# First token tile prepared inside the state-space steps; V of tile 1 and channel 1's transposes moved into channel 0

**Profiler page.** One profiled execution on the slowest core, in us unless ns is written; L12 is line 12 of the kernel. 1 busy time (PEld: TensorE's weight loads), 2 busy tenths in 40 slices (PEclk: granted clock), 3 DMA queues, 4 the chain that ended last, 5 costly groups with the idle time before them and its releaser, 6 DMA issues.

```text
span 263.8 us, 5096 instructions; the slowest of 8 cores (261.8 to 263.8 us)
## 1 busy us (share of the span) xinstructions
PE 183.4 (70%) x1972; PEld 96.6 (37%) x1972; DVE 202.3 (77%) x347; ACT 162.8 (62%) x243; POOL 159.0 (60%) x254
## 2 busy tenths in 40 slices
PE   0003039557469998699859999269599876989781
PEld 0001016435434454344426545035345332444340
DVE  4899997998561587965787866997877887698973
ACT  2895456859520059988577593376707898587630
POOL 3668995659300788765758874487821675573500
PEclk9999999979658999999989999958979997999998
DMA  5896991000070375600036757000000000010011
GB/s 128 255 337 221 350 322 43 2 2 5 5 183 0 123 198 149 170 2 0 0 119 201 194 155 210 1 1 2 0 0 0 2 0 1 0 40 2 0 63 56
DMA packets 7654, 23.38 MB, mean 89 GB/s; under 512 B 1600, under 2 KB 1728, under 8 KB 6464
## 3 DMA queue, kind: packets, MB, share of 16 engines
q1 hardware_dynamic: 7632, 23.08, 29.0%
HBM read 19.67 MB, written 1.05 MB: 79 GB/s over the span
## 4 chain that ended last, share of the span: by engine, by line
PE 34%; POOL 21%; DVE 18%; ACT 14%; issue 11%; DMA 1%; POOLq 0%; DVEq 0%; ACTq 0%
PE ps L892 10%; PE ps L1734 3%; PE ps L1723 3%; PE ps L926 3%; ACT w L147 3%; PE ps L915 3%; PE ps L984 2%; PE ps L398 2%; ACT w L411 2%; PE ps L369 2%; ACT slot L169 1%; POOL f_u3b L1678 1%; DVE ps L638 1%; DVE w L641 1%; PE ps L943 1%
## 5 line engine op out<-in xcount | busy, mean ns | idle before, releaser
L892 PE MATMUL ps<-wi,xT 128*128 128x512 f32 x96 | 45.1, 621 | 0.0
L1734 PE MATMUL ps<-w,wi 128*128 128x512 f16 x128 | 29.0, 379 | 2.2 <-ACT f_gate L1772 1.3
L169 ACT ACTIVATE slot<-slot,w_inv 128x2048 f32<-128x2048 f32 x12 | 23.6, 1996 | 9.6 <-DVE w_inv L165 9.6
L892 PEld LDWEIGHTS ps<-wi,xT 128*128 128x128 f32 x96 | 18.5, 200 | 21.1 <-issue 21.0
L1678 POOL TENSOR_TENSOR f_u3b<-f_vb,wi 128x512 f32<-128x512 f32 x15 | 19.2, 1289 | 11.7 <-ACT f_q3b L1753 6.8
L398 PE MATMUL ps<-w 128*32 128x32 f32 x512 | 12.6, 215 | 11.8 <-POOL first_of_third L536 7.1
L1109 ACT ACTIVATE PT<-ps 128x1024 f32<-128x1024 f32 x16 | 15.5, 1021 | 7.8 <-PE ps L1005 7.8
L1198 DVE TENSOR_REDUCE mneg<-ps 128x4 f16<-128x1024 f32 x16 | 18.7, 1212 | 1.1 <-PE ps L943 1.1
L1734 PEld LDWEIGHTS ps<-w,wi 128*128 128x128 f16 x128 | 12.2, 98 | 17.4 <-ACT f_gate L1772 1.8
L369 PE MATMUL ps<-va,mats 128*128 128x256 f32 x16 | 6.9, 538 | 16.6 <-DVE va L609 16.6
L398 PEld LDWEIGHTS ps<-w 128*32 128x32 f32 x512 | 11.3, 126 | 15.9 <-issue 14.7
(11 more groups left out here) (253 smaller groups left out, 541.7 us busy)
## 6 DMA issues: line engine op xcount, KB each, us to landing
slot<-L_ffn_w SPq DMA_DIRECT2D x12, 1024.0 KB, 8.4
wi<-L_attn_W_in SPq DMA_DIRECT2D x4, 768.0 KB, 8.5
f_re<-w SPq DMA_DIRECT2D x4, 288.0 KB, 2.7
f_im<-w SPq DMA_DIRECT2D x4, 288.0 KB, 3.1
wo<-L_attn_W_out SPq DMA_DIRECT2D x1, 1024.0 KB, 6.1
wi<-L_ffn_g SPq DMA_DIRECT2D x1, 1024.0 KB, 10.8
out<-X SPq DMA_DIRECT2D x4, 256.0 KB, 2.0
small<-s4d_c SPq DMA_DIRECT2D x1, 512.0 KB, 4.4
```

The lines of the kernel that those rows point to most:

```text
L169: act.activation(self.piece(i), self.piece(i), ACT.Tanh, scale=self.inv[:, w:w + 1]).then_inc(self.squashed, 1)
L892: ins = pe.matmul(ps[:, bank, :], xT[:, k, tok], wi[:, k, cols], start=(k == 0), stop=(k == KD - 1))
L1734: ins = pe.matmul(ps[:, 2 * i + j % 2, :], qT[:, t, i, k, :], wT[:, k, 512 * j:512 * j + 512], start=(k == 0), stop=(k == KD - 1))
```

**Old kernel.**

| | before |
|---|---|
| median of 3 runs | 267.38 us |
| profiled execution | 265.9 us |
| its span, slowest core | 263.8 us |
| spans of the 8 cores | 261.8 to 263.8 us |
| TensorE busy | 183.4 us (70%) |
| VectorE busy | 202.3 us (77%) |
| ScalarE busy | 162.8 us (62%) |
| GpSimd busy | 159.0 us (60%) |
| projections (L892), 96 records | 45.1 us, 621 ns each |
| chain that ended last, by engine | PE 34%, POOL 21%, DVE 18%, ACT 14%, issue 11% |

**Task.**

```python
K = dtA[:, :, None] * jnp.arange(512)                  # state space: 256 tokens, 64 states, 512 positions
h = 2 * jnp.einsum('chn,hnl->chl', Cm, jnp.exp(K)).real  # (16, 256, 512): the tokens of 16 channels

Xn = (h - mu) * rsqrt(var + 1e-5) * ln_w + ln_b        # attention, 16 heads of 32
Q, K, V = split(Xn @ W_in, 3)                          # W_in (512, 1536)
Q, K = rope(Q), rope(K)                                # first 16 of each 32, in pairs
out = softmax(Q @ K.T / sqrt(32)) @ V @ W_out + h
h = layernorm(h + out)

# feed-forward with ternary weights: the scale of each weight is mean(|w|)
wq = round(tanh(w / (s + 1e-8))) * arctanh(s)
h = layernorm(h + (silu(xq @ w1q.T) * (xq @ w2q.T)) quantised @ w3q.T)
```

**Modification.** Statistics of tile 0 of channel 0 move from behind step 7 to behind step 4, its inverse deviation on GpSimd behind step 5, its normalisation behind step 5 on VectorE. A new class transposes it on TensorE behind step 6 and copies it into `xT` on ScalarE behind step 7:

```diff
+class FirstTile:
+    BANK = 0
...
+    def transpose(self, pe):
+        pe.wait_ge(self.first_norm.out, 1)
+        for k in range(KD):
+            ins = pe.transpose(self.ps[:, self.BANK, k * P:(k + 1) * P], self.xh[:, 0, k * P:(k + 1) * P], self.mats[:, 0, :])
+        ins.then_inc(self.transposed, 1)
+
+    def to_sbuf(self, act):
+        act.wait_ge(self.attn.ln_loaded, 2 * 16)
+        act.wait_ge(self.transposed, 1)
+        for k in range(KD):
+            ins = act.activation(self.xT[:, k, 0:P], self.ps[:, self.BANK, k * P:(k + 1) * P], ACT.Identity,
+                                 scale=self.attn.ln[:, 0, k:k + 1], bias=self.attn.ln[:, 1, k:k + 1])
+        ins.then_inc(self.out, 1)
...
                 ins.then_inc(s_mm, 1)
+                if k == 6:
+                    first_tile.transpose(pe)
...
                     weights.squash(act, 0, i)
+                if k == 7:
+                    first_tile.to_sbuf(act)
...
                 step(k)
-                if k == STEPS - 1:
+                if k == 5:
                     first_norm.inverse_deviation(pool, 0, 0)
...
                 if k == PER_TILE:
                     to_tokens(0)
-                if k == STEPS - 1:
-
-                    dve.wait_ge(s_x, B)
+                    dve.wait_ge(s_x, 1)
                     first_norm.statistics(dve, 0, 0)
+                if k == PER_TILE + 1:
+                    first_norm.normalise(dve, 0, 0, first_tile.xh[:, 0, :])
```

Iteration -1 becomes `opening`. On TensorE Q and K of tile 0 come first, into banks 1 and 0, then the transposes of tile 1; V of tile 1 and channel 1's transposes are no longer there:

```diff
+            def opening():
+                r = Ring(-1)
+                _, first_s, _ = Ring(-2).of("X", 1)
+                pe.wait_ge(attn.loaded, 16 * KD)
+                pe.wait_ge(first_tile.out, 1)
+                for q in range(2):
+                    project(EARLY_BANK[q], 0, q).then_inc(a_early, 1)
+                transpose_x(Ring(-2), 0, 1)
+                pe.wait_ge(ring_free[first_s], 1)
+                project_qk(r, 2)
+                project_qk(r, 3)
+                values(V_BANK, 0)
+                for i in range(8):
+                    stacks(r, -1, i)
```

They stand in channel 0, behind its second and third row maxima:

```diff
                     ins.then_inc(a_max, 1)
+                    if c == 0 and j == 1:
+                        values(CTX0, 1)
+                        transpose_x(Ring(-1), 1, 0)
+                    if c == 0 and j == 2:
+                        transpose_x(Ring(-1), 1, 1)
-                    if prev and cur and j in (1, 3):
+                    if prev and j in (1, 3):
                         output(j // 2)
```

ScalarE copies Q and K of tile 0 out of PSUM, and copies channel 1's tile 0 into `xT` behind the four weight sums (before, ahead of them):

```diff
+            def opening():
+                for q in range(2):
+                    act.wait_ge(a_early, q + 1)
+                    act.copy(qk[:, 0, q, :], ps[:, EARLY_BANK[q], :]).then_inc(a_early_out, 1)
+                for t in range(TT):
+                    high(-1, t)
+                    high_again(t)
+                for i in range(7):
+                    stack_out(Ring(-1), -1, i)
...
+                if c == 0:
+                    for i in range(weights.QUARTERS):
                         weights.sum_abs(act, 1, i)
+                    x_out(Ring(-1), 0)
+                    for i in range(weights.QUARTERS):
                         weights.squash(act, 1, i)
```

VectorE's order in the opening, and what it takes over in channel 0:

```diff
+            def opening():
+                r = Ring(-1)
+                first_norm.statistics(dve, 0, 1)
+                weights.round(dve, 0, 0)
+                first_norm.normalise(dve, 0, 1, xh[:, 1, :])
+                weights.round(dve, 0, 1)
+                x_out(Ring(-2), 1)
+                qk_out(r, 2)
+                qk_out(r, 3)
+                dve.wait_ge(a_rope[0], 4)
+                rotate(dve, r, 1, a_rope[1], 0)
+                weights.round(dve, 0, 2)
+                values_out(-1, 0, V_BANK)
+                low_parts(dve, -1, 1)
+                weights.round(dve, 0, 3)
+                for t in range(TT):
+                    first_norm.statistics(dve, 1, t)
+                for t in range(TT):
+                    first_norm.normalise(dve, 1, t, xh[:, t, :])
+                last_stack_out(-1)
...
+                    if c == 0 and j == 1:
+                        values_out(-1, 1, CTX0)
+                    if c == 0 and j == 2:
+                        x_out(Ring(-1), 1)
```

More of the change, by code:

```diff
@@ L203, in load_out, with __init__, s4d_phase @@
         sp.dma_start(self.wo[:], self.io["L0_attn_W_out"].rearrange("(k p) f -> p k f", p=P)).then_inc(self.out_loaded, 16)
-def s4d_phase(nc, kept, ps, X, mats, io, weights, attn, first_norm, spare, spare_too):
+class FirstTile:
+    BANK = 0
+    def __init__(self, nc, ctx, ps, mats, attn, first_norm):
+        self.ps, self.mats, self.attn, self.first_norm = ps, mats, attn, first_norm
+        self.xh = ctx.enter_context(nc.sbuf_tensor("xh", [P, TT, D], F32))
+        self.xT = ctx.enter_context(nc.sbuf_tensor("xT", [P, KD, S], F32))
+        self.transposed, self.out = (ctx.enter_context(nc.semaphore("first_" + n)) for n in ("transposed", "out"))
+    def transpose(self, pe):
[10 more added lines that the diff above has]
+        ins.then_inc(self.out, 1)
+def s4d_phase(nc, kept, ps, X, mats, io, weights, first_tile, attn, first_norm, spare, spare_too):
     HC = 32
@@ L726, in attention_phase, with __init__ @@
         a_t, a_tout, a_tout7, a_v, a_vout = sem("a_t"), sem("a_tout"), sem("a_tout7"), sem("a_v"), sem("a_vout")
[L728 to L742, removed]
+        RING_USES = [(-2, "X", 1)]
+        RING_USES += [(-1, *use) for use in (("E", 2), ("E", 3), ("T", 0), ("T", 1), ("X", 0), ("X", 1))]
+        RING_USES += [(0, *use) for use in (("E", 0), ("E", 1), ("E", 2), ("E", 3), ("T", 0), ("T", 1))]
+        RING_USES += [(c, "O", t) for c in range(1, B + 1) for t in range(TT)]
         class Ring:
-            def __init__(self, c, cur, nxt, nn, prev):
-                self.at = uses(cur, nxt, nn, prev)
-                self.base = (2 + sum(len(uses(*flags)) for at, flags in ITERATIONS if at < c)) // 2
+            def __init__(self, c):
+                self.c = c
             def of(self, *use):
[L753 to L762, removed]
+                pos = RING_USES.index((self.c, *use))
+                return RING0 + pos % 2, pos % 2, pos // 2
+        last_outputs_in = Ring(B)
+        EARLY_BANK = (1, 0)
         def bank16(bank):
@@ L772, in rotate @@
                 eng.wait_ge(a_const, 3 * 16)
-            for q in range(2):
-                _, s, m = r.of("E", 2 * t + q)
-                eng.wait_ge(ring_free[s], m + 1)
+            if n == 0 and t == 0:
+                eng.wait_ge(a_early_out, 2)
+            else:
+                for q in range(2):
+                    _, s, m = r.of("E", 2 * t + q)
+                    eng.wait_ge(ring_free[s], m + 1)
             rot = qk[:, t].rearrange("p q (h d) -> p (q h) d", d=DH)[:, :, 0:ROT].rearrange("p h (i e) -> p h i e", e=2)
@@ L819, in gpsimd, with channel @@
             first_norm.inverse_deviation(pool, 0, 1)
-            def it(c, cur, nxt, nn, prev):
+            rotate(pool, Ring(-1), 0, a_rope[0], 0)
+            low_parts(pool, -1, 0)
+            front.arctanh.start(pool, slice(0, 1))
+            front.arctanh.halve(pool, slice(0, 1))
+            for t in range(TT):
+                first_norm.inverse_deviation(pool, 1, t)
+            def channel(c, nxt, prev):
                 def sum_keys(g):
@@ L842, in it @@
                         front.arctanh.halve(pool, second)
-                if prev and cur:
+                if prev:
                     norm.inverse_deviation(pool, c - 1)
@@ L851, in it @@
                     front.power(pool, 1)
[L852 to L861, removed]
-                    low_parts(pool, c, 1)
[L863 to L868, removed]
+                if not direct(c):
+                    for g in range(4):
+                        sum_keys(g)
+                if nxt:
+                    low_parts(pool, c, 1)
                 if c == 1:
@@ L873, in it, with transpose_x @@
                     front.arctanh.halve(pool, second)
-            run(pool, it)
+            for c, ends in CHANNELS_HERE:
+                channel(c, *ends)
         def tensor(pe):
[L877 to L886, removed]
+            def transpose_x(r, b, t):
+                bank, s, n = r.of("X", t)
+                if n:
+                    pe.wait_ge(ring_free[s], n)
+                pe.wait_ge(first_norm.out, TT * b + t + 1)
+                for k in range(KD):
+                    ins = pe.transpose(ps[:, bank, k * P:(k + 1) * P], xh[:, t, k * P:(k + 1) * P], mats[:, 0, :])
+                ins.then_inc(ring_full[s], 1)
             def project(bank, t, n):
@@ L897, in project_qk, with stacks, values, channel @@
                 bank, s, m = r.of("E", j)
-                pe.wait_ge(ring_free[s], m)
+                if m:
+                    pe.wait_ge(ring_free[s], m)
                 project(bank, j // 2, j % 2).then_inc(ring_full[s], 1)
[L901 to L905, removed]
+            def stacks(r, c, i):
+                t = i // 4
+                if i == 0 and c == -1:
```

(200 more changed lines are left out.)

115 lines of the change are left out of this document (34 added, 81 removed).

**Forecast.** The prediction took one long chain of work to bound the opening and ScalarE channel 0's start; 3.4 us lost less 1.5 gained took 267.4 to 269.3, and an earlier clock rise gave 269.0 us, range 265.4 to 271.8.

**Effect.** Slower: a run takes 3.2% more time than it did.

| | before | after |
|---|---|---|
| median, 4 runs each | 266.68 us (265.12 to 269.06) | 274.46 us (273.8 to 275.45) |
| ratio | | 1.032, 95% interval 1.019 to 1.045 |
| profiled execution, its span | 265.9, 263.8 us | 273.8, 272.0 us |
| TensorE busy | 183.4 us | 200.9 us |
| VectorE, ScalarE, GpSimd busy | 202.3, 162.8, 159.0 us | 201.6, 163.7, 157.0 us |

The ratio sets executions of the changed kernel that all had cores at a granted clock of 0.81 against executions of the kernel before of which the one profiled had none, so it is no measure of the order of work alone.

A forecast was written before the change was run, and what follows sets the result against it.

The forecast's parts named there:

- That channel 0 loses 3.4 us: Channel 0's start, bound by ScalarE: weight sums, xT copy and projection in a row take 12.7 us instead of 9.3.
- That the opening gains only 1.5 us: Opening: tile 1's Q and K, with rotation, casts and stack copies, come about 1.5 us earlier, not 5.4.
- new work in the steps: State-space steps: statistics, one normalisation and four transposes put ahead of the last product, together about 1.8 us.
- The handover to tile 1: Opening, between K of tile 0 and Q of tile 1: tile 1's transposes and copy out, 2.1 us.
- The sum of 1.9 us slower: Whole kernel: 3.4 lost in channel 0 less 1.5 gained in the opening, 269.3 us from 267.4.
- With the clock rising a little sooner: TensorE's clock: an earlier rise trims the summed 269.3 us to the forecast 269.0.
- The rival named in the prediction: Opening: TensorE keeps 2.4 GHz after the steps, channel 0 starts 4.8 us earlier, time 266.0 us; no separate chance given.

**Why the prediction was wrong.**

The forecast was 269.0 us (265.4 to 271.8), slower through a loss in channel 0; measured were 274.46 us and a ratio of 1.032. The direction was met by luck: cores with an undisturbed clock became faster. The main cause of the measured time is a third level of TensorE's granted clock, 0.81, neither 1.2 nor 2.4 GHz, which the affected cores kept from about 87 to 245 us, with spells at 1.2 GHz between. On the slowest core TensorE was busy for 200.9 us instead of 183.4 with the same instructions; the affected cores took 270 to 272 us and the untouched ones of the same execution 258.5 to 261.6. The first numbers below compare core 4, untouched, with core 0 before.

- **That channel 0 loses 3.4 us**, since the copy into xT and the projection now stand in one row behind the weight sums: right. On the untouched core the row took 12.7 us (100.47 to 113.17), as forecast, against 9.3 before. With V of tile 1, the transposes and the copies moved back to the opening the kernel took 258.55 us instead of 261.7, and the partition sum came 3.1 us earlier.
- **That the opening gains only 1.5 us**: mis-sized, it was 5.6 (the last stack copy ended at 100.47 instead of 106.07). The first projection began 4.5 us earlier (77.17 to 72.70), where 3.6 were forecast (5.4 less 1.8 of new work in the steps). Q and K of tile 0 took 7.11 instead of 9.10, since the clock was at its full level with them: 2.0 us for which the sum had no term. The handover to tile 1 cost 1.97, close to the 2.1 forecast, and Q and K of tile 1 0.3 more. VectorE's rotation took 2.1 us instead of 3.5 (89.78 to 91.88 against 93.98 to 97.50), since one multiplication took 0.41 instead of 1.38 us: another 1.4 without a term. Together that is 5.6.
- **The sum of 1.9 us slower** therefore had the wrong sign for untouched cores: 3.4 less 5.6 is 2.2 us faster, and the partition sum came at 113.17 instead of 115.4. In a repeat on one chip, two executions of the changed kernel without the 0.81 took 261.7 us beside 265.3 for the kernel before. There the partition sum (TensorE's sum of the second feed-forward weight over the partitions, which ends this stretch of channel 0) came 2.4 us earlier on the average of the eight cores. Another 1.7 us came from one group of matmuls in the feed-forward, 5.1 us on seven of eight cores before and 3.45 on all eight of the profiled execution after, where the clock did not fall to the lower level. The prediction had no term for that, and no run shows its cause.
- **"With the clock rising a little sooner"** is the step that failed. It let TensorE's clock have two levels and counted an earlier rise only as a gain. On core 0 the rise came at about 75 us instead of 81, and at about 87 us the core fell to 0.81, as half the pairs of cores did. That cost the slowest core some 10 to 13 us (272.0 against 258.5 to 261.6 on the untouched cores), and the sum had no term for it. The rival named in the prediction, TensorE at 2.4 GHz behind the steps and 266.0 us, is what core 4 did: its clock stood at 1.00 from 64 to 92 us, Q and K of tile 0 took 7.1 us, and its span was 258.5 us against 263.6 before.

What brings the 0.81 is shown only in part. It always took pairs of neighbouring cores. It is no property of this kernel alone: on two chips the kernel before had it in 9 of 11 and in 4 of 7 executions, on a third in none of 7. The early start of the projections and the part in channel 0 are not needed for it: with tile 1's transposes ahead of Q and K of tile 0, so that TensorE idled about 4 us first, it came on one chip in every pair of all 6 executions, and with the part in channel 0 put back as well again in every pair of 6. It depends on the data: with zeros as the input of the projections it came in 4 of 24 pairs, and in the profiled execution not in those projections. Transfers beside the projections may be part of it. With the first two weight loads held back, the projections of the kernel with the transposes ahead kept the full clock on all eight cores, and the fall moved from 85 to between 110 and 114 us, when TensorE was back at the full clock with the loads running. But such a meeting is neither enough nor needed. In the changed kernel's repeat all eight cores kept 1.00 from 76 to 92 us, beside transfers of 184 to 346 GB/s from 76 to 80, and with the zeros four cores fell at about 200 us with no transfers at all. In the changed kernel the rounding of the first two weight pieces stands some 13 us earlier, so transfers run at 352 GB/s from 76 to 80 us beside projections at 1.00; in the kernel before the clock was at 0.50 beside the transfers up to 80 us, and the full clock met them only from about 88 to 98 us. That this makes the difference is a guess.

The Trainium skill, "TensorE: Matmul & The Clock Gate", Part 1, describes a peak-current limit that takes a whole die to 13/16 of 2.4 GHz and that all-zero operands do not trip. The level (0.81) and the zeros (full clock at 84 us, where data fell to 0.81) agree with this case's traces; here pairs of cores fell, with other pairs of their die at 1.00, and the measurement decides.

Open stays whether the change makes the 0.81 more frequent. The counts point that way (6 of 8 executions of the changed kernel, in the measurement and one repeat, against none of the 8 of the kernel before whose clocks are on record there), but no edit of the changed kernel shows it: with the loads held back in it, one pair still fell in 3 of 4 executions, at a time that no trace has. So part of the 3% may be the chip and the hour. How the chips differ is open too.

**What to carry to other kernels.**

Read the spans and granted clocks core by core before explaining a time: here, in executions without the third level, the changed kernel was 3.6 us faster, with it some cores lost 10 to 13, and the slowest core alone is the metric. When a change starts dense TensorE work earlier, a rise of the clock is not only a gain: look at what the clock does behind it, and judge the change over several executions and more than one chip, against the kernel before on the same chip. And a copy that feeds the next projection goes ahead of a long series that only one later instruction needs: behind it, what followed came 3.1 us later (measured with V and the transposes moved along).

**What the runs showed of the hardware.**

- TensorE's granted clock has a third level, 0.81. It came by pairs of neighbouring cores (0 and 1, or 6 and 7, or all four pairs), lasted in one execution from about 87 to 245 us, and made a projection take 4.49 us instead of 3.70.
- Chips differ in it: the same kernel before had it in 0 of 7, 4 of 7 and 9 of 11 executions on three chips.
- Zeros in the operands kept the full clock where data did not: 4 of 24 pairs against 24 of 24, and in the profiled execution not in the part with the zeros (1.00 from 84 to 100 us, 0.81 from 200 us).
- Transfers beside TensorE's work did not decide it alone: with projections all through, a core kept 1.00 beside 315 GB/s (76 to 80 us) and behind it, and others fell to 0.81 with a DMA share of 0.00 (192 to 204 us).
